# A decoder layer chain on 8 cores: the first queries made by pairs of tiles, own tiles turned into two banks, and mixing, silu and first z products by halves of positions

### What does this kernel compute?

```python
o = o * rsqrt(mean(o * o) + 1e-6) * norm_weight; x = x + o @ o_w.T      # layer 0: linear attention with a decay, by a scan
q = ln(x) @ Wq.T; att = softmax(q k / sqrt(8)); x = x + att v @ Wout.T + bout  # layer 0: cross-attention, 16 heads, 77 keys
logits = einsum('nh,eh->ne', ln(x), router_w)                           # layer 0: 8 experts, the best 2 of them
x = x + gate * ((silu(g) * h) @ down_proj)
# layer 1, attention: every position attends to the two batch entries at its own place
xn = ln(ln(x)) * ln_w + ln_b
mx = silu(ema(xn) + xn * omega)          # a kernel of two steps here: over the two batch entries
z = silu(mx @ Wz.T + bz); q, k = z * gamma + beta; h = laplace(q k + rotary) @ (v * r)
# layer 1, cross-attention: 8 heads of 64, 512 latents and 77 context rows, then a feed-forward
# block with ternary weights and 8-bit activations
```

### What was edited?

- First queries: the first four tiles are normalised, turned, copied, projected, and split in two pairs (`PARTS1`), the other four stay together. VectorE normalises the first pair, ScalarE the second. VectorE does both value slots ahead of this, and splits the statistics of tiles 4 to 7 in two. `shifts(1, 1)` moves behind the second maximum. The first scores use other banks.
- ScalarE copies the expert weights to 16 bits before the loop over halves and no longer in it.
- The router reads the high and low parts in three 16-bit passes; its fp32 copies of the turned tiles (`copy2`) go. VectorE divides earlier ahead of the experts; `turn2(0)` comes after the loop over halves.
- Position-wise attention: the four own tiles are turned into two banks, and mixing, silu and the first z products work on 256 positions at a time.
- Last cross-attention: the third head's scores and the second head's scaling come before the loop over heads, and the last head's values go to a bank of their own.
- Filler products are fewer or stand elsewhere at several places.

```diff
@@ -49,6 +49,7 @@
 X_UP, W_UP = 2.0 ** 8, 2.0 ** 8
 UP_BACK = 1.0 / (X_UP * W_UP)
 PASSES = ((0, 0), (0, 1), (1, 0))
+PARTS1 = (slice(0, HP), slice(HP, SEQ), slice(SEQ, 2 * SEQ))
 PARTS2 = (slice(0, HP), slice(HP, SEQ), slice(SEQ, 2 * SEQ))
 MAGIC = 1.5 * 2.0 ** 23
 TIE = -1e-37
...
@@ -515,17 +523,21 @@
             squares(1)
             act.wait_ge(l_mid, 16)
             act.activation(emat[:, 0:2, :], ema[:, 0:2, :], ACT.Tanh, scale=0.5).then_inc(small_sig, 1)
-            normal(1, 0)
-            def x1_out(b):
-                act.wait_ge(zT_ready, NT + TB * (b + 1))
-                act.activation(xT[:, SEQ * b:SEQ * b + SEQ], B(Z_BANK[1][b]), ACT.Copy).then_inc(x1_copied, 1)
-            def high_q(b):
-                act.wait_ge(q_made, b + 1)
-                act.activation(xhl[:, 0, SEQ * b:SEQ * b + SEQ], B(Q_BANK[b]), ACT.Copy, scale=X_UP).then_inc(x_high, 1)
+            act.wait_ge(norm_shift, NB + 1)
+            for t in (2, 3):
+                act.activation(Z[:, t, :], X[:, t, :], ACT.Identity, scale=rs[:, t:t + 1], bias=shift0[:, t:t + 1]).then_inc(z_ready, 2)
+            def x1_out(n):
+                part = PARTS1[n]
+                act.wait_ge(zT_ready, NT + part.stop // P)
+                act.activation(xT[:, part], B(X1_BANK[n])[:, 0:part.stop - part.start], ACT.Copy).then_inc(x1_copied, 1)
...
@@ -533,7 +545,18 @@
                                bias=vcol[:, V["lnb"]:V["lnb"] + 1]).then_inc(xT_ready, 1)
             x1_out(0)
+            x1_out(1)
             high_q(0)
+            high_q(1)
+            def expert_weights(n):
+                e = slice(NE // 2 * n, NE // 2 * n + NE // 2)
+                act.wait_ge(l_up, 16)
+                act.activation(uphl[:, 0, e, :], w_up[:, e, :], ACT.Copy, scale=W_UP).then_inc(up_high, 1)
+            expert_weights(0)
+            expert_weights(1)
...
                 if h == 0:
-                    high_q(1)
-                    expert_weights(0)
-                if h == 1:
-                    expert_weights(1)
+                    x1_out(2)
                 exp0(h, 0, 0)
+                if h == 0:
+                    high_q(2)
                 exp0(h, 0, 1)
-                if h == 3:
-                    high2(0)
                 exp0(h, 2, 0)
                 exp0(h, 2, 1)
                 if h == 1:
                     magnitudes()
-            copy2(0)
+                    act.activation(rthl[:, 0, :], w_mid[:, M_RT:M_RT + NE], ACT.Copy, scale=W_UP).then_inc(rt_high, 1)
+            high2(0)
             high2(1)
-            copy2(1)
             def second_weight(b):
...
             def mix(l):
-                act.wait_ge(em_ready, l + 1)
-                act.activation(mxT[:, SEQ * l:SEQ * l + SEQ], em[:, l, :], ACT.Silu).then_inc(mx_ready, 1)
+                for n in range(2):
+                    act.wait_ge(em_ready, 2 * l + n + 1)
+                    act.activation(mxT[:, SEQ * l + HP * n:SEQ * l + HP * n + HP], em[:, l, HP * n:HP * n + HP], ACT.Silu).then_inc(mx_ready, 1)
             def z_out(l):
                 act.wait_ge(zz_ready, l + 1)
@@ -691,7 +698,10 @@
             mix(0)
             mix(1)
-            turn(1)
+            act.wait_ge(zT_ready, 3 * NT)
+            for n in range(2):
+                ins = act.activation(xT[:, SEQ + HP * n:SEQ + HP * n + HP], B(OWN_BANK[n])[:, 0:HP], ACT.Identity, scale=col("lnw"), bias=col("lnb"))
+            ins.then_inc(xT_ready, 1)
             z_out(0)
             z_out(1)
...
             outputs(1)
-            mean_squares(1)
             value_rows(1)
-            stream(6, 11)
-            turn(1, range(TB), 6)
-            stream(6, 2)
-            def make_q(b):
-                pe.wait_ge(x1_copied, b + 1)
-                if b == 0:
+            stream(6, 10)
+            def turn_first(n):
+                if n == 1:
+                    pe.wait_ge(v0_made, 1)
+                for i in range(2):
+                    t = 2 * n + i
+                    if n == 0:
+                        pe.wait_ge(z1_first, t + 1)
+                    else:
+                        pe.wait_ge(z_ready, NT + 2 * i + 2)
+                    tr(B(X1_BANK[n])[:, P * i:P * i + P], Z[:, t, :], ident).then_inc(zT_ready, 1)
+            def make_q(n):
+                part = PARTS1[n]
+                pe.wait_ge(x1_copied, n + 1)
+                if n == 0:
                     pe.wait_ge(qk_copied0, 1)
-                if b == 1:
-                    pe.wait_ge(x_low, 1)
-                mm(B(Q_BANK[b]), early[:, E_Q:E_Q + D], xT[:, SEQ * b:SEQ * b + SEQ], start=True, stop=True).then_inc(q_made, 1)
+                if n == 1:
+                    pe.wait_ge(x_done, 1)
+                if n == 2:
+                    pe.wait_ge(negT_copied, 1)
+                mm(B(Q_BANK[n])[:, 0:part.stop - part.start], early[:, E_Q:E_Q + D], xT[:, part], start=True, stop=True).then_inc(q_made, 1)
+            turn_first(0)
+            turn_first(1)
+            stream(6, 1)
             make_q(0)
...
@@ -970,9 +998,13 @@
                 ins.then_inc(zT2_ready, 1)
             def router(b):
-                pe.wait_ge(xT2_copied, b + 2)
+                pe.wait_ge(x2_low, b + 2)
+                if b == 0:
+                    pe.wait_ge(rt_low, 1)
                 for t in range(TB * b, TB * b + TB):
-                    ins = mm(B(LG_BANK[b])[:, NE * (t % TB):NE * (t % TB) + NE], xT[:, P * t:P * t + P], w_mid[:, M_RT:M_RT + NE], start=True, stop=True)
+                    for p, (x, w) in enumerate(PASSES):
+                        ins = mm(B(LG_BANK[b])[:, NE * (t % TB):NE * (t % TB) + NE], xhl[:, x, P * t:P * t + P], rthl[:, w, :],
+                                 start=(p == 0), stop=(p == 2))
...
@@ -1033,19 +1062,20 @@
             scores0(0)
             scores0(1)
-            stream(1, 3)
+            pe.wait_ge(x_done, 2)
+            stream(0, 3)
             scores0(2)
-            pe.wait_ge(x1_copied, 1)
-            turn(1, range(TB, NT))
+            stream(0, 2)
             scores0(3)
-            make_q(1)
+            pe.wait_ge(x_low, 1)
+            turn(1, range(TB, NT), 0)
...
             stream(3, 3)
             pe.wait_ge(v_done, 1)
-            turn(2, range(TB, NT), 3)
-            stream(3, 4)
+            for i in range(TB):
+                if i:
+                    stream(3, 1, 2 * P)
+                pe.wait_ge(z_ready, 2 * NT + TB + i + 1)
+                tr(B(OWN_BANK[i // 2])[:, P * (i % 2):P * (i % 2) + P], Z[:, T_OWN + i, :], ident).then_inc(zT_ready, 1)
+            stream(3, 2)
             def z1(l):
-                pe.wait_ge(mx_ready, l + 1)
-                mm(B(ZZ_BANK[l]), w_mid[:, M_MX + P:M_MX + 2 * P], mxT[:, SEQ * l:SEQ * l + SEQ], start=True, stop=True).then_inc(zz_ready, 1)
+                for part in range(2):
+                    pe.wait_ge(mx_ready, 2 * l + part + 1)
+                    ins = mm(B(ZZ_BANK[l])[:, HP * part:HP * part + HP], w_mid[:, M_MX + P:M_MX + 2 * P],
+                             mxT[:, SEQ * l + HP * part:SEQ * l + HP * part + HP], start=True, stop=True)
...
             def values1(h):
                 pe.wait_ge(tp_copied, h + 1)
                 pe.wait_ge(tc_copied, h + 1)
-                if h >= 1:
+                if 1 <= h < H1 - 1:
                     pe.wait_ge(o1_copied, h)
-                o = B(6)[:, 0:P]
+                o = B(4 if h == H1 - 1 else 6)[:, 0:P]
                 for c in range(KCH):
                     rows = P if c < TB else CTX
...
+            scores1(2)
             pe.wait_ge(qk_low, 4)
             pe.wait_ge(kv_made, 1)
             for h in range(H1):
                 turn_p(h)
-                if h + 2 < H1:
+                if 3 <= h + 2 < H1:
                     scores1(h + 2)
...
-                dve.scalar_tensor_tensor(xhl[:, 1, part], B(Q_BANK[b]), X_UP, xhl[:, 0, part], ALU.mult, ALU.subtract).then_inc(x_low, 1)
+            def low_q(n):
+                part = PARTS1[n]
+                dve.wait_ge(x_high, n + 1)
+                dve.scalar_tensor_tensor(xhl[:, 1, part], B(Q_BANK[n])[:, 0:part.stop - part.start], X_UP, xhl[:, 0, part],
+                                         ALU.mult, ALU.subtract).then_inc(x_low, 1)
             add_scaled(0)
             variances(1, 0, 1.0, EPS)
             ms(1)
             value_slots(0)
+            value_slots(1)
             shifts(1, 0)
+            for t in range(2):
+                dve.tensor_scalar(Z[:, t, :], X[:, t, :], mv[:, t, 0:1], rs[:, t:t + 1], ALU.subtract, ALU.mult).then_inc(z1_first, 1)
             add_scaled(1)
-            variances(1, 1, 1.0, EPS)
-            value_slots(1)
+            for t in range(TB, NT):
+                ins = dve.bn_stats(st[:, t, :], X[:, t, :])
+            ins.then_inc(stats_set, 1)
             low_q(0)
-            shifts(1, 1)
+            low_q(1)
+            dve.wait_ge(stats_set, 1)
+            for t in range(TB, NT):
```

(113 more changed lines are left out.)

31 lines of the change are left out of this document (11 added, 20 removed).

### Where does the old version spend its time?

One profiled execution on the slowest core, in us unless ns is written; L12 is line 12 of the kernel. 1 busy time (PEld: TensorE's weight loads), 2 busy tenths in 40 slices (PEclk: granted clock), 3 DMA queues, 4 the chain that ended last, 5 costly groups with the idle time before them and its releaser, 6 DMA issues.

```text
span 172.6 us, 3512 instructions; the slowest of 8 cores (169.1 to 172.6 us)
## 1 busy us (share of the span) xinstructions
PE 158.2 (92%) x1304; PEld 106.0 (61%) x1304; DVE 129.2 (75%) x370; ACT 96.2 (56%) x217; POOL 29.1 (17%) x72
## 2 busy tenths in 40 slices
PE   6979988999999989999899999989997599999982
PEld 2336833535556546777677776547964368899871
DVE  0288768678697778995999998779899957774660
ACT  2159155476762645399786979277663625656021
POOL 3073368760001010030002000500003000000110
PEclk9999999999999999999999999999999969999999
DMA  4619995000000000000000000000000000000000
GB/s 83 186 32 277 287 351 235 2 4 0 0 6 4 0 4 0 0 0 6 0 0 4 0 2 0 0 4 0 2 0 0 0 0 4 0 0 4 0 0 15
DMA packets 1832, 6.52 MB, mean 38 GB/s; under 512 B 331, under 2 KB 664, under 8 KB 1432
## 3 DMA queue, kind: packets, MB, share of 16 engines
q1 hardware_dynamic: 1528, 6.15, 11.3%
q10 hardware_dynamic: 288, 0.16, 0.4%
HBM read 6.24 MB, written 0.07 MB: 37 GB/s over the span
## 4 chain that ended last, share of the span: by engine, by line
PE 62%; DVE 19%; ACT 6%; DMA 4%; issue 4%; POOL 3%; DVEq 0%; ACTq 0%
PE banks L1005 12%; PE banks L1020 9%; PE banks L1228 6%; PE banks L948 4%; DMA X<-in_x 4%; PE banks L918 4%; PE banks L1210 3%; PE banks L1217 3%; PE banks L784 2%; POOL rs L369 2%; PE banks L879 2%; PE banks L1031 2%; PE banks L779 2%; DVE mx L1383 2%; PE banks L794 2%
## 5 line engine op out<-in xcount | busy, mean ns | idle before, releaser
L369 POOL TENSOR_TENSOR rs<-ve,half 128x2 f32<-128x2 f32 (+3 forms) x14 | 12.3, 879 | 127.9 <-DVE ve L1415 34.8
L784 PE MATMUL banks<-dense 128*128 128x512 bf16 (+1 forms) x93 | 25.4, 392 | 1.4 <-POOL dense L359 1.3
L1005 PE MATMUL banks<-xhl,uphl 128*128 128x512 f16 x96 | 23.3, 379 | 0.0
L633 ACT ACTIVATE turned<-banks,gate 128x128 f32<-128x128 f32 x60 | 17.3, 381 | 1.8 <-PE banks L1020 1.3
L1020 PEld LDWEIGHTS banks<-w_dn,hid 128*128 128x128 f32 x128 | 16.5, 191 | 2.8 <-issue 1.2
L1020 PE MATMUL banks<-w_dn,hid 128*128 128x128 f32 x128 | 17.1, 276 | 0.2 <-ACT turned L633 0.2
L1383 DVE TENSOR_REDUCE mx<-banks 128x8 f32<-128x616 f32 x16 | 12.7, 797 | 5.1 <-PE banks L879 4.9
L551 ACT ACTIVATE turned<-banks 103x1024 f32<-103x1024 f32 (+1 forms) x16 | 12.2, 810 | 7.0 <-PE banks L931 7.0
L784 PEld LDWEIGHTS banks<-dense 128*128 128x128 bf16 x93 | 9.3, 110 | 11.0 <-issue 4.2
L1005 PEld LDWEIGHTS banks<-xhl,uphl 128*128 128x128 f16 x96 | 9.3, 100 | 8.1 <-issue 0.4
L1500 DVE SCALAR_TENSOR_TENSOR hid<-banks,queries 128x512 f32<-128x512 f32 x16 | 11.0, 685 | 1.1 <-ACT queries L622 1.1
(11 more groups left out here) (271 smaller groups left out, 316.7 us busy)
## 6 DMA issues: line engine op xcount, KB each, us to landing
bias<-in_rows SPq DMA_DIRECT2D x1, 1152.0 KB, 12.7
w_up<-in_up SPq DMA_DIRECT2D x1, 1024.0 KB, 10.9
w_heads<-in_heads SPq DMA_DIRECT2D x1, 1024.0 KB, 15.4
w_mid<-in_mid SPq DMA_DIRECT2D x1, 676.0 KB, 7.7
X<-in_x SPq DMA_DIRECT2D x2, 256.0 KB, 7.0
w_dn<-in_down SPq DMA_DIRECT2D x1, 512.0 KB, 11.7
w_ffn<-in_ffn SPq DMA_DIRECT2D x1, 512.0 KB, 13.5
early<-in_early SPq DMA_DIRECT2D x1, 487.0 KB, 8.2
```

Source lines behind the costliest of these rows:

```text
L369: pool.tensor_tensor(o, i, half[0:o.shape[0], 0:o.shape[1]], ALU.pow).then_inc(done, 1)
L633: ins = act.activation(weighted[:, n % 2, P * i:P * i + P], B(DOWN_BANK[n % 2])[:, P * i:P * i + P], ACT.Copy, scale=gate[:, t, e:e + 1])
L784: mm(B(o)[:, 0:width], dense[:, 0:P], dense[:, 0:width], start=True, stop=True)
L1005: ins = mm(o, uphl[:, w, e, FE * s:FE * s + FE], xhl[:, x, SEQ * b:SEQ * b + SEQ], start=(p == 0), stop=(p == 2))
```

### What were the times without the change?

| | before |
|---|---|
| time, median of 3 (range) | 173.27 us (172.96 to 173.85) |
| profiled execution, its own time | 174.39 us |
| its span, slowest core (7) | 172.6 us |
| spans of cores 0 to 7 | 170.8, 169.2, 169.4, 172.4, 169.8, 172.4, 169.1, 172.6 |
| mean granted clock, cores 0 to 7 | 0.999, 1.000, 1.000, 0.990, 1.000, 0.990, 1.000, 0.990 |
| granted clock from 138.3 to 145.0 us | 0.75 on cores 3, 5 and 7; 1.00 on the others |
| granted clock from 160.6 to 172.6 us | 0.91 to 0.95 on cores 0, 1, 2, 4, 6; 0.99 to 1.00 on 3, 5, 7 |
| busy on core 7 | TensorE 158.2 us (92%), VectorE 129.2 (75%), ScalarE 96.2 (56%), GpSimd 29.1 (17%) |
| chain that ended last | TensorE 62%, VectorE 19%, ScalarE 6%, DMA 4% |

### Did it help?

Faster: a run takes 2.7% less time than it did.

| | before | after |
|---|---|---|
| time, median of 5 (range) | 173.27 us (172.96 to 173.97) | 168.69 us (168.24 to 169.16) |
| ratio, 95% interval | | 0.9726 (0.9693 to 0.976), 4.6 us less |
| profiled execution | 174.39 us, span 172.6 (core 7) | 168.24 us, span 166.5 (core 0) |
| spans of the eight cores | 169.1 to 172.6 us | 163.7 to 166.5 us |

The profiled executions differ by 6.1 us, 1.5 more than the medians: before's was slower than its median, after's was the fastest of its kernel, and x had landed 7.55 us into the span in one and 6.59 in the other, nearly 1 us of chance. Executions in which the cores of one half of the chip ran slower, at a lower clock, are left out of all comparisons. The traces are therefore compared stage by stage, each stage from the first instruction of one kind to the first of the next.

A forecast was written before the change was run, and what follows sets the result against it. The prediction took TensorE and VectorE as nearly full in the first loop, and TensorE as full behind the first z product. Gains of 2.0 + 0.9 + 0.9 + 0.3 + 0.7 + 0.2 = 5.0 us gave 168.3 us, between 165.6 and 171.2.

The forecast's parts named there:

- Third head's scores moved into TensorE's idle time, and another bank for the last head: Last attention: scores moved ahead fill TensorE's 2.02 us idle time, gaining 0.92 us; another bank takes about 0.3 from the end.
- The clock kept there: Last attention: a shorter idle time may keep 2.4 GHz, worth some 1.5 us; one chance in two, counted as 0.7.
- Mixing, silu and first z products by halves of positions: Position-wise attention: halves save about 0.35 plus 0.3 us before the first z product, an earlier start 0.3; together 0.9.
- First queries by pairs of tiles: Before the first cross-attention: each step costs about half in pairs, VectorE shares normalisation; 2.0 us kept after losses.
- exponentials that no longer wait behind ScalarE's 1.06 us copy of weights: First cross-attention: ScalarE no longer copies expert weights ahead of the first exponentials; unsized gain within the 2.0 us kept.
- "some" lost to VectorE: First cross-attention: VectorE does both value slots first, with the loop behind nearly full; an unsized loss within 2.0 us kept.
- ScalarE freed of the router's copies: Router: without its copies ScalarE is freer, but this is hardly on the path; 0.2 us.
- The forecast's way to a slower kernel: Earlier full stretch: fewer fillers drop the clock to 1.2 GHz, VectorE delays the low part; 6 us cost, 174.3; slower 0.05.

### Why was the prediction right, and where its terms were off?

The forecast was 168.3 us, 5.0 us less than before; the kernel takes 168.69 us, 4.6 less, ratio 0.9726 (0.9693 to 0.976). The main cause of the outcome is in the last attention: with its part alone on the kernel before (third head's scores ahead of the loop, another bank at the end) the kernel took 0.9869 of the time (0.9834 to 0.9905), 2.3 of the 4.6 us. With the router alone in three 16-bit passes it gained 1.0 us (0.9944), with the pairs of tiles at the start alone 0.5 (0.9969), with the halves in the position-wise attention alone 0.5 (0.9969). The four ratios multiplied give 0.9753, within the interval of the whole.

**Third head's scores moved into TensorE's idle time, and another bank for the last head: 1.2 us forecast.** Right. From the first turned probabilities to the end of the last attention it was 21.64 us at full clock and is 20.51 on all cores, 1.13 less.

**The clock kept there: 0.7 us, as one chance in two of 1.5.** It came, and it is the second half of the main cause. In the profiled executions three of eight cores took 22.8 to 23.1 us in that stretch before and none after, so 1.2 to 1.5 us on the cores that set the end. Over its four executions the kernel with this part alone has none of 32 cores with a mean clock of 0.99, which one such drop makes; the kernel before has 53 in 21 executions of eight cores. The row of core 7 before (start:end, length, busy times, granted clock 0.75):

```profile
138.30:145.00 6.70, 6.70 (x42) 5.06 (x43) 4.10 (x12) 2.53 (x5) 0.00 (x0) 0.75 0.01 2
```

What did it is the idle time in front: with four filler products there and nothing else changed, it shrank from 2.02 to 1.07 us, and all eight cores held 2.4 GHz and took 21.7 us. The time gained with them was only 0.6 us (0.1 to 1.0), as not every execution of the kernel before ends on a core that fell: those that did took 0.9 us more on average than those that did not (173.57 and 172.65 us). Stage by stage the rest of the change comes to 3.96 us (0.8, 1.17, 0.86 and 1.13), which leaves 0.6 of the 4.6 for the clock. So the forecast's 0.7 is near by luck: it stood for all or nothing, and what came was all, at a smaller price than 1.5. Idle time alone does not decide: five cores had the same 2.02 us before and kept their clock.

**Mixing, silu and first z products by halves of positions: 0.9 us.** Right by the trace: 7.68 us to 6.77 up to the first z product, and 0.05 lost behind it; by the time of this part alone 0.5 (0.0 to 1.0).

**First queries by pairs of tiles: 2.0 us kept. This is the step that failed, by more than half.** The first scores did come 2.0 us sooner after x landed (20.2 to 18.2 us on a late core). But from there to the first expert product it takes 38.0 us instead of 36.8, so 0.8 us is kept by the traces, 0.5 (0.0 to 1.1) by the time of this part alone. The forecast counted 1 to 2 us ahead of the scores, something more for exponentials that no longer wait behind ScalarE's 1.06 us copy of weights, and only "some" lost to VectorE. The copy was worth 0.2 us (first exponentials 7.04 us behind the first scores instead of 7.27), and the loss was 1.2. The loop behind is set by VectorE's chain of maxima and the scores that feed it, and the change moved three things to later and worse places in it: the second half's projection (1.13 us) on TensorE from ahead of the fifth scores to ahead of the seventh, its low part (0.68) on VectorE from ahead of the sixth maximum to ahead of the eighth, and GpSimd's addition from beside the maxima onto the two negations (0.96 us for both instead of 0.37). From the fifth maximum to the ninth that is 8.65 us instead of 7.26. How much each of the three costs is not shown.

The Trainium skill (SBUF — State Buffer, section Who interferes with whom) says that a VectorE instruction with two SBUF inputs contends with a GpSimd instruction that reads SBUF, that one in a two-port mode contends with GpSimd too, and that the later one waits until the other has ended. The trace agrees for the first negation: it ends at 37.12 us, as the addition does at 37.09. It has one input, so by the page it would be in a two-port mode, which no trace shows. And the maxima, which read PSUM, took 0.78 to 0.80 us beside the same addition. It agrees too where the addition was held back until behind the negations: the second of two subtractions on VectorE took 1.76 us instead of 0.68 and ended 0.55 us after the addition.

**ScalarE freed of the router's copies: 0.2 us, "hardly on the path".** Off by a factor of about five: the expert stage is 1.17 us shorter (40.55 to 39.38), and the router alone gave 1.0 us. The forecast left out the router's products themselves. TensorE is full there, so most of what they lose is gained: 8 fp32 products of 8 columns had 0.79 and 1.06 us on the chain, 12 of 16 bits have 0.28. And ScalarE's copy was on the path, once, for 0.43 us. That is 1.72 us on the chain, of which 1.17 arrive; with the copies made and waited for again, 0.66 us of the gain went.

So the sum held because two misses cancel, which is luck: the start gave 1.2 us less than forecast, the router 1.0 more. The forecast's way to a slower kernel, fewer fillers and a lower clock in an earlier, full stretch, did not come about in the profiled execution. Its first half did: with the pairs of tiles and their fewer fillers alone, three cores fell to 1.2 GHz from 10 to 15 us (granted clock 0.66), where it cost under 0.1 us. In four of the changed kernel's five executions one or two cores have a mean clock of 0.99, so some drop came there too; where is not known, as they were not profiled. And it was near in a full stretch: when GpSimd's addition was held back behind the negations, TensorE's idle time there grew from 0.8 or 0.9 to 1.32 us, six of eight cores fell to 1.2 GHz, and the kernel took 172.28 us (one execution, with the kernel before at 174.11 beside it).

### What carries over to other kernels?

Count what an earlier start is worth at the next stage's first instruction, not where it begins: here 1.2 of 2.0 us were paid back into the chain behind it. In a stage where TensorE is full, look at the small fp32 products and at every single wait: here 1.17 of 1.72 us of them were gained. And where cores differ in one stretch of an otherwise equal program, read the granted clock there and the idle time in front of it: filling it with the next useful work paid twice here.

### What did the runs show of the hardware?

- A drop of the clock to 1.2 GHz followed an idle time of TensorE of 2.02 us on three to five cores of eight, in four kernels; with 1.26 or 1.07 us in the same place it followed on none of 24 cores. The program and the place are the same for all eight, and what set the fallen cores apart is not shown. In another place, an idle time of 1.32 us on all eight cores was followed by it on six; in a third, idle times of 2.51 and 1.10 us on one core, and of 0.70 and 1.09 us on two others, were followed by it, and on a fourth with 1.27 and 1.10 us not.
- Twelve 16-bit products of 8 columns, each with its own 128x128 weights, took 0.28 us on the chain where other products came before them; eight fp32 ones 0.79. Behind a wait it was 0.44 and 1.06. So three passes of 16 bits took 35 to 42% of the fp32 form.
- An addition on GpSimd that reads SBUF stretched VectorE's small negation from 0.18 to 0.57 us and, in another kernel, the second of two subtractions from 0.68 to 1.76; the addition itself, started 0.23 us after the first subtraction, took 1.58 instead of 1.27. Each ended only after the one that had started before it. The maxima out of PSUM kept their 0.8 us.
